# A four-layer graph network: the last rows of a one-hot gather on row tiles, window sums over column halves, stores on the sync engine's queue

### What is the reference?

```python
def layer2(h, src, dst, type8):          # then a GRU cell on m and h
    A = edge_emb[type8].reshape(-1, 16, 16)
    msg = einsum('emh,eh->em', A, h[src])
    m = segment_sum(msg, dst, num_segments=6250)

def layer4(h, he, src, dst, type90):
    W_rel = matmul(w_comp, V).reshape(90, 16, 16)
    e = concat([h[src] @ Ws.T, he @ Ws.T, h[dst] @ Ws.T], axis=1) @ Wa.T
    msg = einsum('ei,eio->eo', h[src], W_rel[type90]) * e
    return segment_sum(msg, dst, num_segments=6250)
```

### What does the change do?

The last 24 rows of each gather (16 rows of h and 8 fixed rows) now lie four times in one tile, at partitions 0, 32, 64 and 96, once for each pair of part and half, and are multiplied by matmuls placed on row tiles of the array. Their keys come as four loads of [32, 512], and the last comparison covers [128, 512] elements, before [24, 1024]. Window sums of even tiles go to columns 0 to 63 and of odd tiles to 64 to 127; both halves are kept and stored, to rows of twice the width, and added when the sums are read. Stores are issued from the sync engine's queue, out of four buffers; in the relation layer sums alternate between two banks, one of which is that of the folds. Table blocks go from 90 to 80 in the typed layer and from 104 to 97 in the relation layer, so matmul blocks from 112 to 122 and from 87 to 94.

```diff
-LEAD1, DIRECT1, ROWS_AHEAD = 3, 90, 12
-PLAIN, LEAD, DIRECT = 11, 2, 104
+LEAD1, DIRECT1, ROWS_AHEAD = 3, 80, 12
+PLAIN, LEAD, DIRECT = 11, 2, 97
...
+    def add_blocks(to, parts, c):
+        total = parts[0]
+        for x in parts[1:]:
+            link(dve, dve.tensor_tensor(total, total, x, ALU.add))
+        if total.shape[2] == c:
+            return link(dve, dve.tensor_copy(to, total))
+        return link(dve, dve.tensor_tensor(to, total[:, :, 0:c], total[:, :, c:2 * c], ALU.add))
...
+        def load_last_keys(arrived, to, k):
+            for g in range(4):
+                keys = keys_dram[:, k * SE + g // 2 * HE:k * SE + (g // 2 + 1) * HE].rearrange("t (q e) -> t q e", q=1)
+                tok = arrived.by(sp.dma_start(to[QR * g:QR * (g + 1), :], keys.to_broadcast([2, LASTK, HE])), 16)
+            return tok
...
 # typed layer, load_keys(i)
                 k_in[b].by(sp.dma_start(krow[b][:, :], key2_dram[:, e].to_broadcast([P, SE])), 16)
-                k_in[b].by(sp.dma_start(klast[b][0:LASTK, :], key2_dram[:, e].to_broadcast([LASTK, SE])), 16)
-                keys_tok[i] = k_in[b].by(sp.dma_start(klast[b][LASTK:ROWS6, :], key1_dram[:, e].to_broadcast([KK, SE])), 16)
+                keys_tok[i] = load_last_keys(k_in[b], klast[b], PK[i])
...
-            def gather(i, h):
...
-                for p in range(2):
-                    for j in range(GJ):
-                        m = P if j < GJ - 1 else ROWS6
-                        ins = pe.matmul(ps_g[2 * h + p][:, 0:HE], parts[p][0:m, j, :], hot[b][0:m, j, h * HE:(h + 1) * HE],
-                                        start=j == 0, stop=j == GJ - 1)
...
+            def gather(i):
...
+                for g in range(2 * HALVES):
+                    at = slice(QR * g, QR * g + ROWS6)
+                    pe.matmul(ps_g[g][:, 0:HE], last[at, :], hot[b][at, GJ - 1, 0:HE], start=True, stop=False, tile_position=(QR * g, 0))
+                for h in range(HALVES):
+                    for p in range(2):
+                        for j in range(GJ - 1):
+                            ins = pe.matmul(ps_g[2 * h + p][:, 0:HE], parts[p][:, j, :], hot[b][:, j, h * HE:(h + 1) * HE], start=False, stop=j == GJ - 2)
...
             def row_sums(g):
...
                 for j in range(SUP):
-                    ins = pe.matmul(ps_a[at, 0:F], dstw[g % 3][:, j, :], rows[g % RG][:, j, :], start=j == 0, stop=j == SUP - 1, tile_position=(0, g % 2 * WIN))
+                    z = j % 2 * WIN
+                    ins = pe.matmul(ps_a[z:z + WIN, 0:F], dstw[g % 3][:, j, :], rows[g % RG][:, j, :], start=j < 2, stop=j >= SUP - 2, tile_position=(0, z))
...
-            def put_sums(k, ready, bank, turn):
...
-                base = act.value_load(baseI[0:1, k:k + 1], min_val=0, max_val=MROWS - WIN)
...
-                o_out[h].by(act.dma_start(m1_dram[h, bass.ds(base, WIN), :], sums[h][at, :]), 16)
+            def keep_sums(k, ready, turn=0):
...
+                if k >= 4:
+                    act.wait_ge(*out_tok[k - 4])
...
+            def store_sums(k, turn=0):
+                at = slice(turn % 2 * WIN, (turn % 2 + 1) * WIN)
+                base = sp.value_load(baseI[0:1, k:k + 1], min_val=0, max_val=MROWS - WIN)
+                to = m1_dram[k % 2, bass.ds(base, WIN), :]
+                sp.wait_ge(*sum_tok[k])
+                if k >= 2:
+                    sp.wait_ge(*out_tok[k - 2])
...
 # relation layer, gather(i, h): two of the four row tiles at a time
+                for p in (1, 0):
+                    g = 2 * h + p
+                    at = slice(QR * g, QR * g + ROWS6)
+                    ins = pe.matmul(ps_g[p][:, 0:HE], last[at, :], hot[b][at, GJ - 1, 0:HE], start=p == 1, stop=p == 0, tile_position=(QR * g, 0))
...
 # relation layer, add_up
+                    z = j % 2 * WIN
+                    ins = pe.matmul(ps_x[bank][z:z + WIN, 0:C], dst[:, j, :], values[:, j, 0:C], start=j < 2, stop=j >= SUP - 2, tile_position=(0, z))
...
 # both loops
-                    put_sums(k)
+                    keep_sums(k)
+                    store_sums(k)
```

More of the change, by code:

```diff
@@ L57 @@
 ROWS6 = LASTK + KK
+QR = P // 4
 HSCALE = 2.0 ** 11
@@ L285, in program @@
     s_sums = Counted(nc, "sums_zeroed")
-    for m in (m1_dram, m3_dram[0:1], m3_dram[1:2]):
-        sums_zeroed = s_sums.by(sp.dma_start(m.rearrange("s n c -> (s n c)").rearrange("(p k) -> p k", p=P), zf[:, :]), 16)
+    for m, parts in ((m1_dram, 2), (m3_dram, 4)):
+        for m in m.rearrange("s n c -> (s n c)").rearrange("(h p k) -> h p k", h=parts, p=P):
+            sums_zeroed = s_sums.by(sp.dma_start(m, zf[:, :]), 16)
     step(dve, dve.memset(never[:, :, 0], -1.0))
@@ L627, in store_h, with gru_step @@
         need(act, tok)
-    def gru_step(tag):
+    def gru_step(tag, sums):
         gru = ExitStack()
@@ L634, in gru_step @@
         d = dict(Y=sb(gru, tag + "gru_Y", [2 * F + 2, NP]), ps=banks(gru, tag + "gru_ps", 8), free={})
-        m = [sb(gru, f"{tag}gru_m{i}", [P, NT, F]) for i in range(2)]
-        for i in range(2):
-            m_tok = s_load.by(sp.dma_start(m[i][:, :, :], m1_dram[i, 0:NP, :].rearrange("(t p) f -> p t f", p=P)), 16)
+        spare = gates[:, :, :].rearrange("p t c -> p (t c)").rearrange("p (i t c) -> p i t c", i=2, c=2 * F)
+        m = [spare[:, i, :, 0:x.shape[1]] for i, x in enumerate(sums)]
+        for i, x in enumerate(sums):
+            m_tok = s_load.by(sp.dma_start(m[i], x[0:NP, :].rearrange("(t p) f -> p t f", p=P)), 16)
         step(dve, dve.memset(Z[:, :, 2 * F:2 * F + 2], 1.0))
@@ L665, in gru_step, with finish @@
         return x_tok
[L667 to L671, removed]
+    def add_blocks(to, parts, c):
[5 more added lines that the diff above has]
+        return link(dve, dve.tensor_tensor(to, total[:, :, 0:c], total[:, :, c:2 * c], ALU.add))
+    def finish(tag, l3, sums):
+        M = [sb(l3, f"{tag}M{i}", [P, NT, x.shape[1]])[:, :, :] for i, x in enumerate(sums)]
+        both = sb(l3, f"{tag}M_both", [P, NT, 2 * F])
+        for i, x in enumerate(sums):
+            m_tok = s_load.by(sp.dma_start(M[i], x[0:NP, :].rearrange("(t p) f -> p t f", p=P)), 16)
         link(dve, dve.tensor_tensor(q1[:, :, :], H[:, :, :], under(t_u[:, 2 * F:3 * F], NT), ALU.mult))
@@ L675, in finish @@
         need(dve, m_tok)
-        link(dve, dve.tensor_tensor(M[0][:, :, :], M[0][:, :, :], M[1][:, :, :], ALU.add))
-        link(dve, dve.tensor_tensor(q1[:, :, :], M[0][:, :, 0:F], over(mean[:, :], F), ALU.mult))
-        link(dve, dve.tensor_tensor(q1[:, :, :], q1[:, :, :], M[0][:, :, F:2 * F], ALU.add))
+        add_blocks(both[:, :, :], M, 2 * F)
+        link(dve, dve.tensor_tensor(q1[:, :, :], both[:, :, 0:F], over(mean[:, :], F), ALU.mult))
+        link(dve, dve.tensor_tensor(q1[:, :, :], q1[:, :, :], both[:, :, F:2 * F], ALU.add))
         x_tok = link(dve, dve.tensor_tensor(X[:, :, :], X[:, :, :], q1[:, :, :], ALU.add))
@@ L986, in layers_general @@
         store_h(h_tok)
-        edge_sums(tag + "L1", h_dram, m1_dram[0], F, (R8, t["type_8"], emb, None, None))
+        m1_rows, m3_rows = (m.rearrange("s n c -> (s n c)")[0:MROWS * c].rearrange("(n c) -> n c", c=c) for m, c in ((m1_dram, F), (m3_dram, 2 * F)))
+        edge_sums(tag + "L1", h_dram, m1_rows, F, (R8, t["type_8"], emb, None, None))
         nc.all_engine_barrier()
-        x_tok = gru_step(tag)
+        x_tok = gru_step(tag, [m1_rows])
         h_tok = norm(x_tok)
@@ L1003, in layers_general @@
         l3 = ExitStack()
[L1004 removed]
+        edge_sums(tag + "L3", h_dram, m3_rows, F, (R90, t["type_90"], rel, t["he"], t_u))
         nc.all_engine_barrier()
[L1006 removed]
+        finish(tag, l3, [m3_rows])
     class Passes:
@@ L1278, in gather_tables @@
             wide = wide if wide is not None else sb(s, f"h_wide{s_load.n}", [P, GJ, KK * F])
-            parts = [sb(s, f"h_part{s_load.n}_{p}", [P, GJ, KK * F], F16) for p in range(2)]
+            parts = [sb(s, f"h_part{s_load.n}_{p}", [P, GJ - 1, KK * F], F16) for p in range(2)]
+            last = sb(s, f"h_last{s_load.n}", [P, KK * F], F16)
             fold = sb(s, f"fold{s_load.n}", [P, F], F16)
@@ L1284, in gather_tables @@
             s_wide.by(act.dma_start(wide[:, 0:GJ - 1, :], h_dram[0:full, :].rearrange("(j p k) f -> p j (k f)", p=P, k=KK)), 16)
-            tok = s_wide.by(act.dma_start(wide[0:LASTK, GJ - 1, :], h_dram[full:NP, :].rearrange("(p k) f -> p (k f)", k=KK)), 16)
-            for p in range(2):
-                far_tok = s_far.by(act.dma_start(parts[p][LASTK:ROWS6, GJ - 1, :], t["far"]), 16)
+            for g in range(4):
+                tok = s_wide.by(act.dma_start(wide[QR * g:QR * g + LASTK, GJ - 1, :], h_dram[full:NP, :].rearrange("(p k) f -> p (k f)", k=KK)), 16)
+                far_tok = s_far.by(act.dma_start(last[QR * g + LASTK:QR * g + ROWS6, :], t["far"]), 16)
             dve.wait_ge(*tok)
[L1289 to L1294, removed]
+            hi, lo, src = parts[0][:, :, :], parts[1][:, :, :], wide[:, 0:GJ - 1, :]
```

(144 more changed lines are left out.)

30 lines of the change are left out of this document (14 added, 16 removed).

### What does the profiler show before the change?

The page is one execution under the profiler, slowest core; times in us unless marked ns, Lnnn a source line. Parts: engine busy times, 40 slices in busy tenths (PEclk is TensorE's granted clock), DMA queues, the critical chain, the costliest instruction groups (busy, mean ns, idle before and its releaser), DMA issues. The chain is left out here.

```text
span 4283.4 us, 75257 instructions
## 1 busy us (share of the span) xinstructions
PE 3634.9 (85%) x27763; PEld 2041.2 (48%) x27763; DVE 2677.7 (63%) x6502; ACT 1141.7 (27%) x2256; POOL 2075.8 (48%) x1925
## 2 busy tenths in 40 slices
PE   3677666799999987999999999466899999999995
PEld 2455554354445544444444444243455555555553
DVE  7999997212222115777666666333699877777775
ACT  1555553001110002333333333113422222222221
POOL 0000002670000003878777777404577777777775
PEclk7999998799989987999999999676799999899987
DMA  5343343783243663222221211367722222222222
GB/s 155 57 83 57 57 83 111 304 298 153 111 160 130 237 262 84 43 43 43 42 40 37 42 39 38 72 212 255 237 51 51 48 44 46 46 46 42 46 46 31
DMA packets 488925, 426.03 MB, mean 99 GB/s; under 512 B 391443, under 2 KB 425757, under 8 KB 477289
## 3 DMA queue, kind: packets, MB, share of 16 engines
q1 hardware_dynamic: 377440, 375.68, 27.8%
q0 software_dynamic: 56960, 28.03, 5.6%
q10 hardware_dynamic: 54154, 17.42, 1.9%
HBM read 328.35 MB, written 92.58 MB: 98 GB/s over the span
## 5 line engine op out<-in xcount | busy, mean ns | idle before, releaser
L1410 POOL DMA_INDIRECT rows<-typed_table,ring x720 | 859.9, 1194 | 250.6 <-issue 218.5
L1127 PE MATMUL L_ps<-ring,L_T 128*128 128x448 fp8e4 (+1 forms) x4802 | 692.6, 397 | 75.5 <-DMA ring<-adj 53.9
L1758 PE MATMUL l_ps_g<-ring,h_part 128*128 128x512 f16 (+1 forms) x2436 | 619.3, 389 | 0.0
L489 PE MATMUL cells<-keys,lows 128*128 128x294 f16 (+4 forms) x2744 | 386.7, 285 | 196.6 <-DVE keys L465 179.6
L1728 POOL DMA_INDIRECT ring<-typed_table,l_idxA x432 | 474.4, 1098 | 162.2 <-issue 129.8
L1127 PEld LDWEIGHTS L_ps<-ring,L_T 128*128 128x128 f16 (+1 forms) x4802 | 338.5, 107 | 418.1 <-issue 72.4
L1728 POOL DMA_INDIRECT l_rows<-typed_table,l_idxA x400 | 441.9, 1105 | 121.9 <-issue 119.8
L465 DVE TENSOR_SCALAR keys<-iotaC,recs 128x294 f16<-128x294 f16 (+4 forms) x1960 | 462.2, 313 | 0.0
L1134 DVE SCALAR_TENSOR_TENSOR L_Y<-L_ps,L_scale,dinvB 128x448 f32<-128x448 f32 x98 | 66.9, 684 | 617.0 <-PE L_ps L1127 617.0
L489 PEld LDWEIGHTS cells<-keys,lows 128*128 128x128 f16 x2744 | 285.9, 141 | 295.5 <-DVE keys L465 285.0
L1430 PE MATMUL ps_g<-hot,h_part 128*128 128x512 f16 (+1 forms) x1568 | 398.8, 389 | 8.8 <-DVE hot L1420 8.8
(11 more groups left out here) (252 smaller groups left out, 4531.0 us busy)
## 6 DMA issues: line engine op xcount, KB each, us to landing
ring<-adj SPq DMA_DIRECT2D x71, 2744.0 KB, 10.4
adj<-ring SPq DMA_DIRECT2D x14, 2744.0 KB, 8.7
typed_table<-ring SPq DMA_DIRECT2D x49, 765.0 KB, 4.9
krow<-src_div_row SPq DMA_DIRECT2D x112, 256.0 KB
l_krow<-src_div_row SPq DMA_DIRECT2D x87, 256.0 KB
l_trow<-type_row SPq DMA_DIRECT2D x98, 180.0 KB
attr<-in_he POOLq DMA_DIRECT2D x25, 512.0 KB, 7.1
rows<-typed_table,ring POOLq DMA_INDIRECT x720
```

The costliest lines, as they stand in the source:

```text
L489: ins = pe.matmul(to, lows[g // QG % 3][:, :, g % QG * KT + j], keys[g % OB][:, j, (a1 - a) * NT:(b1 - a) * NT], start=j == FIRST[h], stop ...
L1127: ins = pe.matmul(bank[at:at + rows, 0:CH], d["T"][:, k, 0:rows], ring[r][:, k, :], start=n < side, stop=n >= NT - side, tile_position=(0, ...
L1410: r_tok_[g] = r_in[b].by(pool.indirect_dma_start(rows[b][:, j, :], None, t1_dram, bass.IndirectOffsetOnAxis(ap=idxA[:, k * SUP + j:k * SUP ...
L1758: ins = pe.matmul(ps_g[p][:, 0:HE], parts[p][0:m, j, :], hot[b][0:m, j, h * HE:(h + 1) * HE], start=j == 0, stop=j == GJ - 1)
```

### What were the times without the change?

| what | before |
|---|---|
| median time | 4291.82 us |
| profiled execution | 4287.17 us, span 4283.4 us |
| PE busy | 3634.9 us (85%) |
| DVE (VectorE) busy | 2677.7 us (63%) |
| POOL (GpSimd) busy | 2075.8 us (48%) |
| ACT (ScalarE) busy | 1141.7 us (27%) |
| mean granted TensorE clock | 0.905 |

### What was predicted before the run?

GpSimd and PE were taken to be full at once in both edge stretches, so both must shed work. Typed layer 35 us and relation layer 50 us, minus about 10 us for wider reads, gave 75 us less: 4,217 us, range 4,150 to 4,300.

### Did it help?

Slower: a run takes 6.9% more time than it did.

The changed kernel takes 4590.61 us (4580.72 to 4595.36) against 4293.36 us before: ratio 1.0694, 95% interval 1.0682 to 1.0705, so 297 us slower. The profiled execution took 4588.99 us with a span of 4584.9 us.

The account below looks back on a forecast made before the run.

Parts of the forecast that it names:

- Four row tiles: Typed layer's PE turn: four row tiles run in one matmul's time, saving three slots of 0.247 us, 0.74 us.
- Column halves: Typed layer's window sums: half of 1.15 us a block, with fewer such blocks per turn; 0.57 us less a turn.
- A typed turn: Typed layer: 122 turns of 8.0 us against 112 of 9.3 us, 66 us less before the key queue.
- the gather's term: Typed layer's PE turn: three matmul slots of 0.247 us go, 0.74 us less a turn.
- 10.9 us of TensorE's work: Relation layer: PE's busy 12.65 us a turn falls to about 10.9 us, 94 turns being 1,020 us.
- the price of the late keys: Key loads queue behind stores: half the typed gain goes, leaving 35 us; with shared bank, a third of relation's, leaving 50.
- The adverse case: Late keys or serial row tiles: typed turn stays 9.3 us, relation returns some 40 us, near 4,345 us; slower 0.16.
- Reading wider sums: Where sums are read: reading them twice as wide and adding them costs about 10 us, an estimate.
- the 121 us and 79 us that the fewer blocks free: GpSimd fetches: 90 to 80 typed blocks free 121 us; 7 fewer relation blocks free 79 us.

### Why was the prediction wrong?

**The main cause.** The forecast was 4,217 us, 75 us less than before. The kernel got 297 us slower because the loads of the next keys stand in the sync engine's queue behind stores that cannot be issued before the turn's sums exist, and because these loads became five issues (3.2 us) where three had been (1.2 us). The comparisons of every second turn begin late, TensorE idles and its clock falls. With the key loads issued ahead of the stores and all else as changed, the kernel took 4036.1 us in place of 4590.6, 554 us less, and less than before the change. With the four short loads left out but the others still behind the stores it took 4117.2 us. The kernel before with the stores moved alone took 4265.6 us, no loss. Most of the loss takes both, the place and the loads; with the four loads left out, the place still costs 81 us (4117.2 against 4036.1). That the turn had also become shorter makes the loop tighter; this was added up and not run by itself.

**What held: the parts are cheaper, the row tiles by more than was forecast.** Four row tiles were to run in the time of one matmul, which was priced at three slots of 0.247 us, 0.74 us less a turn. They do run side by side: the next matmul starts 0.33 us after the first of the four. But a whole gather fell from 6.86 us to 5.51 us (2001.72 to 2007.23 in a turn of the changed kernel that did not wait), 1.35 us less. One gather of the kernel before, its next work starting at 2013.47:

```profile
2006.61 6.93 PE L1430 MATMUL ps_g<-dinvB,h_part 128*128 128x512 f16 x28
```

The price was too low because 0.247 us is the mean of the matmuls with 128 rows; one with 24 rows among them had 0.39 us of busy time (32.5 us for 84). The Trainium skill, "TensorE: Matmul & The Clock Gate", section "Part 3: Packing small matmuls — row/col tiling", gives a measured speedup of 3.07 times for four row tiles with 512 columns. The traces lie on both sides of it: the four row tiles are 2.6 times as fast as four slots of 0.216 us (24 matmuls with 128 rows in 5.19 us), and 4.7 times as fast as four of the matmuls with 24 rows that they replaced.

Column halves were to halve the window sums; these fell by a third, from 0.072 to 0.047 us a record. A typed turn was forecast at 8.0 us before the queue is counted; with the keys ahead of the stores it measured 7.7 us (52 turns in 400 us): the gather's term was too small by 0.6 us, and that of the sums a little too large (forecast 0.57 us; 41.0 us in 43 turns before and 26.0 us in 52 turns are 0.45 us). For the relation layer 10.9 us of TensorE's work were forecast, and a turn there took 10.7 us (56 in 600 us).

**The step that failed: the price of the late keys.** The forecast saw that the key loads would queue behind the stores and that "the prefetch of a whole turn goes", and took off half of the typed layer's gain and a third of the other's. No term stood for the issues or the arrival of the keys: that was a guess where a chain had to be added up, from the end of a gather over sums, store, issues, landing (the arrival of the data) and comparisons to the end of the next gather from the same buffer. In the changed kernel this is 1.9 us to the first key issue, 3.2 us of issues, 3.6 us to landing, 2.9 us of comparisons and 8.3 us of gather, 19.9 us for two turns; with the gather at its quick 5.5 us it would still be 17.1 us. The forecast's two turns of 8.0 us, before anything is taken off for the queue, are 16.0 us; the loop is longer, so the loop sets the time. With the slow gathers it measured 9.76 us a typed turn, where 9.3 us had been, and 14.0 us a relation turn (50 in 700 us), where 13.5 us had been.

**The adverse case was named, and too mild.** It put late keys at 9.3 us a typed turn and 4,345 us in all, with the relation layer still gaining. Two things were missing. The relation layer has the same queue: VectorE waited 166 us of 700 for keys there. And the stall was counted once, but part of it is paid again: TensorE waited 67.3 us in 20 turns, 3.4 us each, and the 24 matmuls behind such a wait took 1.9 us longer than in the turns between (148.2 us for 491 against 107.9 us for 483), because they ran in part at the lower clock.

**Moving blocks raised the bill.** Taking 17 blocks from GpSimd was to free it; but a path whose turn is set by a loop pays for each block. With the old division the changed kernel took 4426.4 us, so 164 of the 297 us come with the blocks moved and 133 us are lost without that. GpSimd did not gain from the relief: in the typed layer its 640 fetches waited 233.7 us for row buffers that TensorE had not emptied, and it ran from 1671 to 2809 us, longer than the 720 fetches before (1662 to 2740 us).

**Reading wider sums** was put at 10 us. From the issue of the read to the first use of the added sums, it took 31.2 us in place of 27.4 after the typed layer and 23.7 us in place of 15.5 at the end of the kernel, 12 us together; the size was about right.

### What carries over to other kernels?

Before an operation moves to another engine's queue, write down what stands behind it in that queue and from where its wait is released: a store waits for the end of a turn, and a prefetch behind it turns into a load on demand. Add up the whole loop through that queue, issues included, and compare it with the turns that the other savings leave; a loop of 17 us fits into two turns of 9.3 us and not into two of 7.7. Move the division of work between two engines only after the path that takes more of it has been seen to be faster.

### What was not expected of the hardware?

The clock added more than half to the price of a stall. In the changed kernel the granted clock was 0.87 in the typed layer and 0.86 in the relation layer, against 0.97 and 0.99 in the same layers with the keys ahead of the stores, though TensorE had the same matmuls to do. In a turn that did not wait it was 1.00 (2.4 GHz) during the gather, 2002.04 to 2007.23 us; after 2.87 us of idle time it was 0.50 (1.2 GHz) from 2011.91 to 2017.55 us, and the first half of the next gather ran there at 0.43 us from one start to the next in place of 0.22. Over 20 such turns the wait was 3.4 us and the slower gather 1.9 us more.

The indirect fetches of the relation layer got shorter by themselves: 1.10 us on average before (and 1.10 us with only the stores moved), 1.00 to 1.01 us in the change and with the keys ahead of the stores. Over 776 fetches that is some 75 us; with the 121 us and 79 us that the fewer blocks free that is 275 us, from which the wider reads take 12 us; the kernel with the keys ahead of the stores beats the kernel before by 257 us. Which part of the change shortens a fetch stays open. It is not the division of blocks nor the queue of the stores: with the old division a fetch took 1.01 us, with the stores back on ScalarE's queue 1.00 us.

A short load held the sync queue no less than a long one: the median issue of the four of 32 KB took 0.59 us in the changed kernel, that of the 256 KB load beside them 0.42 us. Two short loads of the kernel before (32 and 16 KB) had become four of 32 KB, and the issues of a turn's keys went from 1.2 us to 3.2 us. With only the stores moved, a short load of 32 KB took 0.42 us to issue; what makes these longer was not tried.
